# Transposing attention probabilities for two batches or four heads at once, and the value product in 64x64 tiles

## The chip, the cores and the metric

The kernel runs on one core of a Trainium2 chip. The metric is the device time of one execution in microseconds, as the median of several runs. Engines are called TensorE (matmuls and transposes), VectorE, ScalarE, GpSimd and SyncE (SP), which issues the transfers.

## What is computed

One layer of a decoder in float32 on 64 batches of 128 tokens with 128 features. First a causal linear attention with 16 heads of 64 is added to the input, then a cross-attention to 77 context tokens per batch, then a product with the signs of a 128x128 matrix. The change is in the cross-attention:

```python
lat = layernorm(layernorm(x), ln_l_w, ln_l_b)        # (64, 128, 128)
ctx = layernorm(context, ln_c_w, ln_c_b)             # (64, 77, 128)
q = (lat @ Wq).reshape(b, n, H, D).transpose(0, 2, 1, 3)      # H = 16, D = 64
k, v = jnp.split(ctx @ Wkv, 2, axis=-1)                       # each as (b, H, 77, D)
attn = jnp.clip(jnp.einsum('bhnd,bhsd->bhns', q, k) * scale, -11.0, 11.0)
attn = jax.nn.softmax(attn, axis=-1)
out = jnp.einsum('bhns,bhsd->bhnd', attn, v)
out = out.transpose(0, 2, 1, 3).reshape(b, n, INNER) @ Wo + bo
```

## The kernel before

The kernel has two stages, each a block of five instruction streams that run side by side and wait for one another only on semaphores. Each engine works through its own stream in the order in which it is written, so the order of the calls in the code is the order on the engine. The first stage is the linear attention; the second is the cross-attention with the last product. The change touches the second stage alone.

The second stage takes the 64 batches in 16 groups of GB = 4, and the 16 heads of a group in NQ = 4 quarters of QH = 4 heads. A quarter q of group g is step u = 4 g + q. Values that need more than the product's own precision are held as a high and a low part, and such a product is three matmuls (`three`, L1044). ScalarE makes the high part when it copies a result out of PSUM, VectorE subtracts it from the result to make the low part.

In step u TensorE does, in this order: `g_heads` for the next step (the keys' side of the scores, L1049, two heads at a time), `scores` for this step (L1109, two batches at a time), and then the rest for the step before: `pt_part` transposes the probabilities, `pv_part` multiplies them with the values, and `wo_step` (L1101) multiplies a result with the output matrix. In even quarters `wo_step` stands between the two halves of the transposes, in odd quarters it stands right after the first two `g_heads`, ahead of the scores. Work that comes once a group is set between: `v_step` (L1057) computes the values v for a third (j) of the group's context rows and for a half of the heads, six times a group; `ct_transposes`, `lt_transposes`, `ft_transposes`, `fin_transposes` and `ffn` are the layernorms' and the last product's.

ScalarE evicts and exponentiates: `exp_part` (L1255), `g_ev_part`, `pt_ev_part`, `ot_ev_step`, `v_ev` (all copies through L1236), `ct_hi_step`, `lat_hi_step` (L1276), `ft_hi_step`, `copy_over`. VectorE makes the low parts (`g_lo_part` L1379, `ot_lo_step` L1386, `lat_lo_step` L1370 and L1373, `ft_lo_step` L1411), and in `exp_sums` (L1394 to L1401) clips the exponentials, sums them and takes the reciprocal. `last_residual` (L1417) adds the last product to X. GpSimd multiplies the exponentials with the reciprocals in place (`divide`, L1023), and only then may TensorE transpose them.

PSUM has eight banks. P_S and P_S + 1 hold scores, and later the value product; P_PT and P_PT + 1 hold the transposed probabilities, and at other times a v_step's result (P_VB) or the tokens' transposes (P_TB). P_MISC is shared by seven uses in a group, in the order v0, v1, ct, v2, ft, ff, v3; each user waits on the semaphore misc2 until the one before has been read out, so v3 (the second `v_step` of quarter 3) waits for `last_residual`, which reads ff.

The values reach their place through memory moves. A `v_step` yields 102 or 103 of the 308 context rows, which do not end where a batch ends. ScalarE copies them to v_rows, and SP moves them to v2, where each batch's 77 keys begin at partition 0 (`move`, L979): twelve transfers a group. TensorE waits for them on v_in[0] in quarter 1 and on v_in[1] in quarter 3.

Of the kernel before, what the change touches and what calls it, by code (L numbers as in the profile page):

```python
# [5 lines left out]
def decoder_layer(nc, x, ctx_in, wq1, wk1, wv1, wo1, proj, lnl_w, lnl_b, lnc_w, lnc_b,  # L6
# [21 lines left out]
    NP = NH // 2  # L28
# [16 lines left out]
    with stack:  # L45
# [849 lines left out]
        with ExitStack() as pb:  # L895
# [12 lines left out]
            e = bsb("b_e", [128, 2, GB, QC])  # L908
            sums = bsb("b_sums", [128, GB * QH])
            rsum = bsb("b_rsum", [128, GB * QH, 1])  # L910
            pt = bsb("b_pt", [C, GB, QH, S])
            v2 = bsb("b_v2", [C, GB, NH, HD])

            NV = 3
            v_cut = [-(-GC * j // NV) for j in range(NV + 1)]
            VR = max(v_cut[j + 1] - v_cut[j] for j in range(NV))
            v_rows = bsb("b_v_rows", [VR, 2, NV, HALF])

            def v_segments(j):

                t, found = v_cut[j], []
                while t < v_cut[j + 1]:
                    n = min(v_cut[j + 1], (t // C + 1) * C) - t
                    found.append((t - v_cut[j], t // C, t % C, n))
                    t += n
                return found

            V_MOVES = 16 * sum(len(v_segments(j)) for j in range(NV))
            ot2_hi, ot2_lo = bsb("b_ot_hi", [128, 2, W], F32R), bsb("b_ot_lo", [128, 2, W], F32R)
# [16 lines left out]
            v2_mm = bsem("v2_mm")  # L946
            vb_ev = bsem("vb_ev")
# [20 lines left out]
            with nc.Block() as block:  # L968

                @block.sync  # L970
                def _(sp):
# [7 lines left out]
                    def move(half, j, staged, n):  # L979
                        sp.wait_ge(staged, n)  # L980
                        for r, b, c, k in v_segments(j):
                            sp.dma_start(v2[c:c + k, b, half * NP:(half + 1) * NP, :],
                                         v_rows[r:r + k, half, j, :].rearrange("r (h d) -> r h d", d=HD))\
                              .then_inc(v_in[half], 16)

                    def group(g, first, last):
                        def at(kind):
                            return m_use(g, first, last, kind) + 1

                        move(0, 2, misc2, at("v0"))  # L990
                        move(1, 0, misc2, at("v1"))
                        move(1, 1, vb_ev, 2 * g + 1)
                        move(1, 2, misc2, at("v2"))
                        if not last:
                            move(0, 0, vb_ev, 2 * g + 2)
                        if not first:
                            store(g - 1, m_use(g, first, last, "ff"))
                        if not last:
                            move(0, 1, misc2, at("v3"))
# [492 lines left out]
```

## Time and profile before

| what | value |
|---|---|
| median of 3 runs | 1392.16 us (1391.04 to 1392.52) |
| the profiled execution | 1390.72 us |
| its span (first to last instruction in the trace) | 1388.7 us |
| TensorE busy | 1346.1 us, 97% |
| VectorE busy | 1031.5 us, 74% |
| ScalarE busy | 1026.9 us, 74% |
| GpSimd busy | 439.9 us, 32% |

Busy time is the time in which an engine has at least one instruction at work. Matmuls are pipelined: one that takes 0.27 us can follow another after 0.06 us, so what a matmul costs is read from the distance of the starts, and a row with x8 merges eight of them. The second stage begins at about 696 us of the span.

### The profile page before, as it was taken

Reading aid. Unit: us, or ns where it says so; the run is one execution under the profiler, and the core shown is the slowest. Engines: PE = TensorE matmul, PEld = TensorE weight load, DVE = VectorE, ACT = ScalarE, POOL = GpSimd, SP = SyncE. Lnnn points to the kernel's source line nnn. Section 1 sums busy time; section 2 is a strip of 40 time slices with the busy share of each in tenths; the row PEclk is TensorE's granted clock in tenths of the full one; section 3 lists DMA queues with packets and bytes.
Section 4 is the critical chain, followed back from the end, with each engine's and each line's share of the span. In section 5 each row is a group of like instructions: output and inputs, shape, how many; then the busy total and the mean of one; then the engine's idle time right before and its main releaser. Section 6 shows DMA issues by size and latency. Waiting matters only on the chain.

```text
span 1388.7 us, 46833 instructions
## 1 busy us (share of the span) xinstructions
PE 1346.1 (97%) x18189; PEld 1146.5 (83%) x18189; DVE 1031.5 (74%) x2486; ACT 1026.9 (74%) x2066; POOL 439.9 (32%) x334
## 2 busy tenths in 40 slices
PE   8999999999999999999789999999999999999995
PEld 7778788877788878787578988988988988988984
DVE  5877777777777777777666777777777777777763
ACT  6777777777777777777467777777777777777773
POOL 2222222222222222222333334344334344334321
PEclk9999999999999999999989999999999999999998
DMA  9300000000000000000011110111110111110110
GB/s 235 86 3 0 0 0 0 0 0 0 0 0 0 0 0 0 0 0 1 2 32 32 38 38 24 44 38 39 37 38 24 44 38 39 37 38 24 44 39 22
DMA packets 35586, 35.95 MB, mean 26 GB/s; under 512 B 3739, under 2 KB 24155, under 8 KB 35547
## 3 DMA queue, kind: packets, MB, share of 16 engines
q1 hardware_dynamic: 35387, 35.37, 9.0%
q8 instruction: 28, 0.46, 0.1%
q14 instruction: 11, 0.09, 0.0%
q10 hardware_dynamic: 160, 0.03, 0.0%
HBM read 11.01 MB, written 4.19 MB: 11 GB/s over the span
## 4 chain that ended last, share of the span: by engine, by line
PE 47%; issue 1%; DVE 1%; ACT 1%; POOL 0%; POOLq 0%; ACTq 0%
PE PS L1045 10%; PE PS L1046 9%; PE PS L1047 9%; PE PS L1137 9%; PE PS L1128 8%; PE PS L1067 2%; PE PS L1097 1%; PE PS L1098 1%; PE PS L1075 0%; ACT b_e L1255 0%; DVE b_sums L1396 0%; POOL b_e L1023 0%; ACT b_g_hi L1236 0%; ACT b_pt L1236 0%; DVE b_e L1394 0%
## 5 line engine op out<-in xcount | busy, mean ns | idle before, releaser
L733 POOL TENSOR_TENSOR a_fq<-a_e_q,a_r_q 128x512 f32<-128x512 f32 x128 | 164.7, 1287 | 471.4 <-ACT a_e_q L609 471.4
L1023 POOL TENSOR_TENSOR b_e<-b_e,b_rsum 128x1232 f32<-128x1232 f32 x64 | 144.1, 2251 | 428.5 <-DVE b_rsum L1401 428.5
L606 ACT ACTIVATE a_r_q<-PS 128x512 f32<-128x512 f32 x128 | 76.7, 599 | 153.1 <-PE PS L351 153.1
L771 DVE TENSOR_TENSOR a_am<-PS,causal 128x512 f32<-128x512 f32 x256 | 164.4, 684 | 28.1 <-PE PS L423 28.1
L1236 ACT ACTIVATE b_pt<-PS 77x512 f32<-77x512 f32 x256 | 137.8, 590 | 41.0 <-PE PS L1128 40.4
L789 DVE TENSOR_TENSOR a_ot_lo<-PS,a_ot_hi 128x512 fp32r<-128x512 f32 x128 | 88.5, 692 | 98.1 <-ACT a_ot_hi L628 98.1
L431 PEld LDWEIGHTS PS<-a_v,a_am 64*64 64x64 f32 x6144 | 118.9, 134 | 47.6 <-issue 47.6
L431 PE MATMUL PS<-a_v,a_am 64*64 64x65 f32 x6144 | 142.9, 222 | 6.2 <-DVE a_on L784 2.9
L1379 DVE TENSOR_TENSOR b_g_lo<-PS,b_g_hi 128x308 fp32r<-128x308 f32 x256 | 112.5, 476 | 44.1 <-ACT b_g_hi L1236 43.4
L1386 DVE TENSOR_TENSOR b_ot_lo<-PS,b_ot_hi 128x512 fp32r<-128x512 f32 x128 | 82.4, 685 | 80.8 <-ACT b_ot_hi L1236 80.8
L1128 PE MATMUL PS<-ident,b_e 128*77 128x128 f32 x1024 | 133.2, 273 | 0.6 <-ACT b_pt L1236 0.6
L1137 PE MATMUL PS<-b_pt,b_v 77*64 77x128 f32 x2048 | 129.5, 277 | 0.7 <-ACT b_pt L1236 0.7
L1128 PEld LDWEIGHTS PS<-ident,b_e 128*77 128x77 f32 x1024 | 119.3, 147 | 9.5 <-issue 0.5
L1255 ACT ACTIVATE b_e<-PS 128x308 f32<-128x308 f32 x256 | 105.0, 428 | 26.8 <-PE PS L1047 25.6
L1137 PEld LDWEIGHTS PS<-b_pt,b_v 77*64 77x64 f32 x2048 | 110.1, 137 | 13.7 <-issue 12.6
L1236 ACT ACTIVATE b_g_hi<-PS 128x308 fp32r<-128x308 f32 x256 | 105.7, 430 | 7.9 <-PE PS L1047 7.1
L423 PE MATMUL PS<-a_fq,a_fk 64*64 64x128 f32 (+1 forms) x4096 | 109.9, 244 | 1.1 <-issue 1.1
L1236 ACT ACTIVATE b_ot_hi<-PS 128x512 fp32r<-128x512 f32 x128 | 69.6, 595 | 41.7 <-PE PS L1137 41.7
L423 PEld LDWEIGHTS PS<-a_fq,a_fk 64*64 64x64 f32 x4096 | 98.9, 134 | 1.5 <-issue 1.4
L1396 DVE TENSOR_REDUCE b_sums<-b_e 128x16 f32<-128x1232 f32 x64 | 91.9, 1436 | 2.2
L784 DVE TENSOR_TENSOR a_on<-PS,a_rden 128x512 f32<-128x512 f32 x128 | 88.5, 692 | 5.7
L766 DVE SCALAR_TENSOR_TENSOR a_fk<-a_e_k,a_r_k 128x512 f32<-128x512 f32 x128 | 87.5, 684 | 0.0
(198 smaller groups left out, 3563.3 us busy)
## 6 DMA issues: line engine op xcount, KB each, us to landing
b_v<-b_v_rows SPq DMA_DIRECT2D x64, 154.0 KB
b_v<-b_v_rows SPq DMA_DIRECT2D x32, 104.0 KB
b_v<-b_v_rows SPq DMA_DIRECT2D x32, 102.0 KB
CX<-in_ctx SPq DMA_DIRECT2D x1, 2464.0 KB
out_x<-X SPq DMA_DIRECT2D x16, 128.0 KB, 1.8
out_x<-X SPq DMA_DIRECT2D x32, 64.0 KB, 2.1
b_v<-b_v_rows SPq DMA_DIRECT2D x32, 52.0 KB
b_v<-b_v_rows SPq DMA_DIRECT2D x32, 50.0 KB
```

The costliest lines, as they stand in the source:

```text
L423: mm = pe.matmul(PS[S_HALVES[half], B_A + h, queries], fk[r, p % 2, keys], fq[r, p % 2, queries], start=True, stop=True)
L431: return pe.matmul(PS[S_HALVES[to], B_O + b % 2, at:at + HD + 1], am[S_HALVES[keys], p % 2, h, b, S_HALVES[queries]], v[S_HALVES[keys], b, ...
L733: pool.tensor_tensor(fq[:, p % 2], e_q[:], r_q[:], ALU.add).then_inc(fq_done, 1)
L771: dve.tensor_tensor(am[:, p % 2, j].rearrange("k (c e) s -> k c e s", e=2), PS[:, B_A + j, :].rearrange("k (c e s) -> k c e s", e=2, s=S), ...
L1023: pool.tensor_tensor(rows, rows, rsum[:].broadcast_to([128, GB * QH, C]), ALU.mult)\
L1045: pe.matmul(dst, w_hi, x_hi, start=start, stop=False)
L1046: pe.matmul(dst, w_hi, x_lo, start=False, stop=False)
L1047: return pe.matmul(dst, w_lo, x_hi, start=False, stop=stop)
L1128: mm = pe.transpose(PS[0:C, P_PT + b % 2, i * S:(i + 1) * S], e[:, q % 2, b, i * C:(i + 1) * C], ident)
L1137: mm = pe.matmul(PS[i * HD:(i + 1) * HD, P_S + pp, b * S:(b + 1) * S], v2[:, b, QH * q + 2 * pp + i, :], pt[:, b, 2 * pp + i, :], start=Tr ...
L1236: act.activation(dst, src, ACT.Copy).then_inc(done, 1)
L1379: dve.tensor_tensor(g_lo[:, q % 2, :, c], PS[:, P_G + i % 2, 0:GC].rearrange("p (b c) -> p b c", c=C), g_hi[:, q % 2, :, c].bitcast(F32), ...
```

## The change

The 77 keys of a batch are divided into 64 inner and 13 outer ones (the last 64 of an even batch and the first 64 of an odd one are inner, so the inner keys of a pair of batches lie side by side). One transpose of 128 columns then takes the inner keys of two batches for one head, and another takes the outer keys (13, filled with zeros to 16) of two batches and four heads. A quarter has 8 + 2 transposes instead of 16. The value product runs in tiles of 64 keys by 64 columns, four of which lie in the array at the same time; an inner pass over the 64 keys starts each sum and an outer pass over the 64 rows of outer keys completes it, where the values of a head stand in the 16 rows of that head and the rows of the other heads hold zeros.

The values follow the same division. A `v_step` with j = 0 now computes the 52 outer rows of the group, from copies of their columns that ScalarE makes (`cto_step`, four copies of 26 columns), and j = 1 and 2 compute the 128 inner rows of a pair, which ScalarE evicts straight to their place. Only the outer rows are moved by SP: 16 transfers of 13 rows for each half of the heads. GpSimd's divide no longer works in place: it writes inner and outer probabilities to pm and pl, in three instructions. On VectorE in quarter 3, `ft_lo_step` moves behind the sums and `lat_lo_step` ahead of `last_residual`; on TensorE `lt_transposes` moves ahead of the value product. `wo_step` waits for both halves of the value product's low part instead of one.

```diff
-            e = bsb("b_e", [128, 2, GB, QC])
+            e = bsb("b_e", [128, 2, 2, QH, 2, C])
...
+            KM, KL = 64, 16
+            KO = C - KM
+            INNER_KEYS = slice(KO, KO + 2 * KM)
+            T_HALVES = (slice(0, 64), slice(64, 128))
...
-                    def move(half, j, staged, n):
+                    def move(half, staged, n):
+
                         sp.wait_ge(staged, n)
-                        for r, b, c, k in v_segments(j):
-                            sp.dma_start(v2[c:c + k, b, half * NP:(half + 1) * NP, :],
-                                         v_rows[r:r + k, half, j, :].rearrange("r (h d) -> r h d", d=HD))\
-                              .then_inc(v_in[half], 16)
+                        for b in range(GB):
+                            for i in range(QH):
+                                to = (b % 2) * 64 + i * KL
+                                sp.dma_start(v2l[to:to + KO, b // 2, half * NP + i:(half + 1) * NP:QH, :],
+                                             v_outer[b * KO:(b + 1) * KO, half, i::QH, :]).then_inc(v_in[half], 16)
...
+                    def divide(u, q, begin):
...
                         pool.wait_ge(inverted, u + 1)
-                        pool.tensor_tensor(rows, rows, rsum[:].broadcast_to([128, GB * QH, C]), ALU.mult)\
-                            .then_inc(p_ready, 1)
+                        if not begin:
+                            pool.wait_ge(pt_mm, N_PT * (u - 1))
+                        pool.tensor_tensor(pm[:, q % 2].rearrange("s p i b c -> s (p i) b c"), keys,
+                                           factor.broadcast_to([128, 2 * QH, 2, KM]), ALU.mult).then_inc(p_ready, 1)
+                        for b in range(2):
+                            keys = both[:, :, KM + C:] if b else both[:, :, 0:KO]
+                            pool.tensor_tensor(pl[:, q % 2, :, b, :, 0:KO], keys.rearrange("s (p i) c -> s p i c", p=2),
+                                               factor[:, :, b].rearrange("s (p i) o -> s p i o", p=2)
+                                               .broadcast_to([128, 2, QH, KO]), ALU.mult).then_inc(p_ready, 1)
...
                     def wo_step(q, n):
                         for pp in range(2):
-                            pe.wait_ge(ot_ev, 2 * (n - 1) + pp + 1)
+                            pe.wait_ge(ot_ev, 2 * n)
...
-                    def pt_part(q, v, bs, begin):
+                    def pt_inner(q, v):
+
+                        pe.wait_ge(p_ready, 3 * (v + 1))
+                        for pair in range(2):
                             for i in range(QH):
-                                mm = pe.transpose(PS[0:C, P_PT + b % 2, i * S:(i + 1) * S],
-                                                  e[:, q % 2, b, i * C:(i + 1) * C], ident)
+                                mm = pe.transpose(PS[:, P_PT + pair, i * S:(i + 1) * S],
+                                                  pm[:, q % 2, pair, i].rearrange("s b c -> s (b c)"), ident)
                             mm.then_inc(pt_mm, 1)
...
+                    def pt_outer(q, v):
+
+                        pe.wait_ge(pt_ev, N_PT * v + 1)
+                        for pair in range(2):
+                            mm = pe.transpose(PS[:, P_PT, pair * S:(pair + 1) * S],
+                                              pl[:, q % 2, pair].rearrange("s b i c -> s (b i c)"), ident)
+                        mm.then_inc(pt_mm, 1)
+
+                    def pv_tiles(q, values, probabilities, begins, ends):
+
                         for pp in range(2):
-                            for b in bs:
-                                for i in range(2):
-                                    mm = pe.matmul(PS[i * HD:(i + 1) * HD, P_S + pp, b * S:(b + 1) * S],
-                                                   v2[:, b, QH * q + 2 * pp + i, :], pt[:, b, 2 * pp + i, :],
-                                                   start=True, stop=True)
...
+                            for pair in range(2):
+                                for r in range(2):
+                                    for i in range(2):
+                                        mm = pe.matmul(PS[T_HALVES[i], P_S + r, (2 * pp + pair) * S:(2 * pp + pair + 1) * S],
+                                                       values[T_HALVES[r], pair, QH * q + 2 * pp + i, :],
+                                                       probabilities(T_HALVES[r], pair, 2 * pp + i),
+                                                       start=begins and pp + pair == 0, stop=ends and pp + pair == 2)
+                                    if ends and pp + pair == 2:
+                                        mm.then_inc(pv_mm, 1)
+
+                    def pv_step(q, v):
+                        pe.wait_ge(pt_ev, N_PT * v + 2)
+                        pe.sem_inc(pv_begun, 1)
+                        pv_tiles(q, v2m, lambda r, pair, i: ptm[r, pair, i, :], True, False)
+                        pe.wait_ge(pt_ev, N_PT * v + 3)
+                        pe.sem_inc(pv_begun, 1)
+                        pv_tiles(q, v2l, lambda r, pair, i: ptl[r, pair, :], False, True)
...
+                                pt_outer((q - 1) % NQ, u - 1)
+                            if q == 3 and not last:
+                                pe.wait_ge(pt_ev, N_PT * (u - 1) + 2)
+                                lt_transposes(g + 2)
...
-                                pv_part((q - 1) % NQ, u - 1, (0, 1))
+                                pv_step((q - 1) % NQ, u - 1)
...
                             if q == 3 and not last:
-                                pe.wait_ge(pt_ev, GB * u)
-                                lt_transposes(g + 2)
-                            if previous:
-                                pv_part((q - 1) % NQ, u - 1, (2, 3))
-                            if q == 3 and not last:
+                                pe.wait_ge(cto_done, 4 * (g + 2))
                                 v_step(0, 0, ctn_hi, ctn_lo, None)
                                 v_step(1, 0, ctn_hi, ctn_lo, at("v3"))
...
+                    def cto_step():
+
+                        for to, ct in ((cto_hi, ctn_hi), (cto_lo, ctn_lo)):
+                            keys = ct[:].bitcast(F32).rearrange("d (p k) -> d p k", p=2)
+                            for b in range(2):
+                                act.activation(to[:].rearrange("d (p b k) -> d p b k", p=2, b=2)[:, :, b, :],
+                                               keys[:, :, KM + C:] if b else keys[:, :, 0:KO], ACT.Copy).then_inc(cto_done, 1)
...
+                    def pt_inner_ev(v):
+                        for pair in range(2):
+                            act.wait_ge(pt_mm, N_PT * v + pair + 1)
+                            copy(ptm[:, pair], PS[:, P_PT + pair, :].rearrange("c (h s) -> c h s", s=S), pt_ev)
+
+                    def pt_outer_ev(v):
+                        act.wait_ge(pt_mm, N_PT * (v + 1))
+                        copy(ptl[:], PS[:, P_PT, 0:2 * S].rearrange("c (p s) -> c p s", s=S), pt_ev)
...
                             if q == 3 and not last:
                                 act.wait_ge(ctn_ready, g + 2)
+                                cto_step()
                                 copy_over()
                                 lat_hi_step(g + 2)
...
-                            if q == 3 and not first:
-                                ft_lo_step(g)
                             if q == 2 and not last:
                                 ct_lo_step(g + 2, m_use(g, first, last, "ct"))
                             exp_sums(u, q)
                             if q == 3 and not first:
-                                last_residual(g - 1, g)
+                                ft_lo_step(g)
                             if q == 3 and not last:
                                 lat_lo_step(g + 2)
+                            if q == 3 and not first:
+                                last_residual(g - 1, g)
```

## Rows read from the trace of the kernel before

**Rows 1.** Stretch 800 to 1000 us: busy PE, PEld, DVE, ACT, POOL; clock, DMA, GB/s

```profile
800.00:1000.00 200.00, 200.00 (x1719) 179.92 (x1718) 151.55 (x387) 152.57 (x326) 76.23 (x52) 1.00 0.12 37
```

**Rows 2.** Chain of waits, 1000 to 1100 us (start us, us, what)

```profile
by line: PE PS L1045 21.4%; PE PS L1046 19.2%; PE PS L1047 19.2%; PE PS L1137 17.6%; PE PS L1128 16.8%; PE PS L1067 3.1%; PE PS L1097 1.2%; PE PS L1098 0.9%; PE PS L1075 0.8%
...
1005.85 0.87 PE PS L1128 x8
...
1015.19 0.87 PE PS L1128 x8
...
1025.90 0.87 PE PS L1128 x8
...
1036.81 0.87 PE PS L1128 x8
...
1047.51 0.87 PE PS L1128 x8
```

**Rows 3.** Timeline of TensorE, quarter 3's second v_step, then quarter 0 (start us, us, what)

```profile
1032.45 0.39 PE L1045 MATMUL PS<-wv_hi,b_ctn_hi 128*103 128x512 f32 x1
...
1036.64 1.03 PE L1128 MATMUL PS<-ident,b_e 128*77 128x128 f32 x8
1037.44 0.48 PE L1045 MATMUL PS<-b_ot_hi,wo_hi 128*128 128x512 f32 x1
...
1038.92 1.03 PE L1128 MATMUL PS<-ident,b_e 128*77 128x128 f32 x8
1039.89 1.97 PE L1137 MATMUL PS<-b_pt,b_v 77*64 77x128 f32 x32
1041.78 0.48 PE L1045 MATMUL PS<-wv_hi,b_ct_hi 128*102 128x512 f32 x1
```

**Rows 4.** Timeline of TensorE in the first stage, its 64x64 tiles

```profile
329.65 0.70 PE L431 MATMUL PS<-a_v,a_am 64*64 64x65 f32 x32
330.17 0.85 PE L423 MATMUL PS<-a_fq,a_fk 64*64 64x128 f32 x32
330.83 0.41 PE L431 MATMUL PS<-a_v,a_am 64*64 64x65 f32 x16
```

**Rows 5.** Timeline of ScalarE, quarter 3 (two rows) and quarter 0

```profile
1026.38 1.08 ACT L1236 ACTIVATE b_pt<-PS 77x512 f32<-77x512 f32 x2
...
1030.75 0.78 ACT L1276 ACTIVATE b_lat_hi<-PS,lnl_b_sb,lnl_w_sb 128x512 fp32r<-128x512 f32 x1 [1.14 <-PE PS L1067]
...
1041.46 1.09 ACT L1236 ACTIVATE b_ot_hi<-PS 128x512 fp32r<-128x512 f32 x2 [0.83 <-PE PS L1137]
```

**Rows 6.** Instructions by form, 760 to 1360 us (busy us, mean ns, idle before)

```profile
L1023 POOL TENSOR_TENSOR b_e<-b_e,b_rsum 128x1232 f32<-128x1232 f32 x58 | 130.6, 2251 | 370.5 <-DVE b_rsum L1401 370.5
L1236 ACT ACTIVATE b_pt<-PS 77x512 f32<-77x512 f32 x230 | 123.8, 590 | 35.2 <-PE PS L1128 34.7
...
L1236 ACT ACTIVATE b_g_hi<-PS 128x308 fp32r<-128x308 f32 x228 | 94.2, 430 | 4.7 <-PE PS L1047 4.0
```

**Rows 7.** Timeline of VectorE: quarter 2, quarter 3, quarter 0, and after quarter 1

```profile
1018.98 0.25 DVE L1401 RECIPROCAL b_rsum<-b_sums 128x16 f32<-128x16 f32 x1
...
1031.05 0.63 DVE L1417 TENSOR_TENSOR X<-PS,X 128x512 f32 x1
1031.59 0.75 DVE L1370 SCALAR_TENSOR_TENSOR PS<-PS,lnl_w_sb,b_lat_hi 128x512 f32<-128x512 f32 x1
...
1033.04 1.28 DVE L1386 TENSOR_TENSOR b_ot_lo<-PS,b_ot_hi 128x512 fp32r<-128x512 f32 x2
...
1042.09 1.29 DVE L1386 TENSOR_TENSOR b_ot_lo<-PS,b_ot_hi 128x512 fp32r<-128x512 f32 x2 [2.00 <-ACT b_ot_hi L1236]
...
1052.09 1.29 DVE L1386 TENSOR_TENSOR b_ot_lo<-PS,b_ot_hi 128x512 fp32r<-128x512 f32 x2 [1.52 <-ACT b_ot_hi L1236]
```

**Rows 8.** SP's transfers of the values, and landing of the stores (ns min/median/max; KB, us)

```profile
L982 SPq DMA_DIRECT2D b_v<-b_v_rows x172: 687/781/881, 761.8 to 1355.6; - x172
...
out_x<-X SPq DMA_DIRECT2D x28, 64.0 KB, 2.2
```

More of the change, by code:

```diff
@@ L1033, in group @@
                                 norm_power(pool, norm_ffn, g - 1)
-                            divide(NQ * g + q, q)
+                            divide(NQ * g + q, q, first and q < 2)
+                    pool.memset(v2l[:], 0.0).then_inc(v2l_zeroed, 1)
+                    pool.memset(pl[:], 0.0).then_inc(v2l_zeroed, 1)
+                    pool.wait_ge(v2l_zeroed, 2)
                     group(0, True, False)
@@ L1060, in v_step @@
                             pe.wait_ge(misc2, i)
-                        s, c = slice(v_cut[j], v_cut[j + 1]), slice(half * HALF, (half + 1) * HALF)
-                        three(PS[0:v_cut[j + 1] - v_cut[j], P_VB if i is None else P_MISC, :], hi[:, s], lo[:, s],
-                              wv2_hi[:, c], wv2_lo[:, c]).then_inc(v2_mm, 1)
+                        c = slice(half * HALF, (half + 1) * HALF)
+                        bank = P_VB if i is None else P_MISC
+                        if j:
+                            mm = three(PS[:, bank, :], v_keys(hi, j), v_keys(lo, j), wv2_hi[:, c], wv2_lo[:, c])
+                        else:
+                            mm = three(PS[0:GB * KO, bank, :], cto_hi[:], cto_lo[:], wv2_hi[:, c], wv2_lo[:, c])
+                        mm.then_inc(v2_mm, 1)
                     def four_transposes(bank, src, done):
@@ L1175, in group @@
                                         pe.wait_ge(res_done, g)
-                                pt_part((q - 1) % NQ, u - 1, (0, 1), first and q == 1)
+                                pt_inner((q - 1) % NQ, u - 1)
                             if q == 3 and not first:
@@ L1215, in _ @@
                     pe.wait_ge(ctn_ready, 1)
+                    g_heads(0, range(QH), ctn_hi, ctn_lo, 0)
+                    pe.wait_ge(cto_done, 4)
                     v_step(0, 0, ctn_hi, ctn_lo, 1)
-                    g_heads(0, range(QH), ctn_hi, ctn_lo, 0)
                     v_step(1, 0, ctn_hi, ctn_lo, 2)
@@ L1248, in v_ev @@
                         act.wait_ge(v2_mm, n)
-                        r = slice(0, v_cut[j + 1] - v_cut[j])
-                        copy(v_rows[r, half, j, :], PS[r, bank, :], done)
+                        h = slice(half * NP, (half + 1) * NP)
+                        to = v2m[:, j - 1, h, :] if j else v_outer[:, half, :, :]
+                        copy(to, PS[0:2 * KM if j else GB * KO, bank, :].rearrange("c (h d) -> c h d", d=HD), done)
                     def exp_part(q, u, bs):
@@ L1336, in _ @@
                     act.wait_ge(ctn_ready, 1)
+                    cto_step()
+                    g_ev_part(0, 0, range(QH))
+                    v_ev(0, 0, 1, P_MISC, misc2)
                     copy_over()
-                    v_ev(0, 0, 1, P_MISC, misc2)
-                    g_ev_part(0, 0, range(QH))
                     v_ev(1, 0, 2, P_MISC, misc2)
@@ L1345, in _ @@
                     group(NG - 1, False, True)
-                    pt_ev_part(NQ * NG - 1, range(GB))
+                    pt_inner_ev(NQ * NG - 1)
+                    pt_outer_ev(NQ * NG - 1)
                     ot_ev_step(NQ * NG - 1)
```

99 lines of the change are left out of this document (43 added, 56 removed).

## The prediction

> **What bounds the kernel now.** I read the busy time by stretches first (look for the engine without gaps), then the chain of waits (which engine its pieces name), then the timelines of single engines over one group (who starts right after whom), and last the durations by form. In the second stage TensorE is busy without a gap, at full clock, while VectorE and ScalarE have about a quarter of the time free [rows 1]. The chain of waits says the same in another way: over 100 us every piece of it is TensorE, 17.6% in the value product (L1137) and 16.8% in the transposes of the probabilities (L1128) [rows 2]. So time taken from TensorE is gained until another chain closes. The same rows give the rhythm. The first transposes of a quarter end the phase of g_heads and scores; call their start T1 (quarter q = 1), T2, T3, T0. From T1 to T2 are 9.34 us, T2 to T3 10.71, T3 to T0 10.91, T0 to T1 10.70: a group takes 41.66 us (1047.51 - 1005.85), 16 groups some 667 us [rows 2]. The chain notes a start 0.17 us after the timeline's (1036.81 and 1036.64), which the differences do not feel.
>
> One quarter in TensorE's timeline (q = 0): eight transposes 0.80 us, wo_step 1.48, eight transposes 0.97, 32 value matmuls 1.89, then v_step [rows 3]. Together 5.14; the other 5.56 of the 10.70 are v_step and the next quarter's head.
>
> **What TensorE saves.** A transpose is 0.109 us (0.87 / 8) [rows 2]. Sixteen become 8 + 2. A value matmul now takes 0.059 us (1.89 / 32), two of them side by side [rows 3]. There are still 32 in a quarter (2 passes x 2 x 2 x 2 x 2), but of 64x64, four side by side. The first stage runs such tiles: 32 of them, half with 128 and half with 64 columns, in 0.66 us [rows 4]; per column 128-wide tiles then cost 0.0275 each, 16 of them 0.43 us. The first stage also has the same sem_inc between two blocks of tiles, and 0.66 us is so little above the tiles' own time that I charge nothing for it. So the quarter becomes 0.80 + 1.48 + 0.32 (two transposes and the 0.10 that the second eight now pay on entry) + 0.86 = 3.46 instead of 5.14: 1.68 us saved, 6.7 a group, 107 in all, if TensorE never waits. The v_steps keep their 512 columns and so their time; how many rows come out changes nothing in it.
>
> **Where TensorE will wait.** A shorter quarter leaves less time for evictions, so I walk the four quarters with the waits of the diff. Prices: a ScalarE eviction of 512 columns follows another by 0.49 us and ends 0.59 after its start (two are 1.08); one of 308 columns takes 0.43 [rows 5, 6]. The new 256-column one lies between nothing and 0.59; I take 0.39, on the line through 308 and 512. ScalarE starts about 0.2 after the last issue of what it reads, and a woken engine about 0.05 after the releaser's end.
>
> *q = 0.* The outer transposes start at T0 + 2.28 and end issuing at 2.50; their eviction is done at 3.09. The inner pass ends at 3.03, so the outer one starts at 3.14 and ends at 3.57. Now both heads' banks finish together, and wo_step waits for both. From the product's end that takes 0.15 to ScalarE's start, 0.63 to VectorE's start (1042.09 - 1041.46) and 1.29 for two subtractions: 2.1 [rows 5, 7]. So wo_step can start at 5.7; TensorE is there at 3.57 + 0.79 + 0.84 = 5.20 (v_step; six matmuls of 308). It waits 0.5. T1 is then 5.70 + 3.93 = 9.63: 1.07 saved.
>
> *q = 1.* Only v_step (0.77) lies between the transposes, and ScalarE evicts it before the outer probabilities: inner pair 0.64 to 1.72, v 1.77, outer 2.26 to 2.65. The inner pass ends at 2.32, the outer starts at 2.70: 0.38 lost. The quarter that follows has no early wo_step. 1.68 - 0.38 = 1.30 saved.
>
> *q = 2.* As q = 0, but VectorE is now late: from the end of the subtractions after q = 1 (1053.38) to that of the reciprocal (1019.23 + 41.66) it has 7.5 us of work in one piece, and the reciprocal ends now 4.2 us after T2 (1019.23 - 1015.02) [rows 2, 7]. With T2 earlier by more than that chain, it ends at T2 + 4.65, the two subtractions at 5.94, wo_step starts at 6.0: T3 is T2 + 9.93, 0.78 saved.
>
> *q = 3.* Here the order on VectorE changes: lat_lo now stands ahead of last_residual. last_residual frees the bank that the second v_step (j = 1) needs, and lat_lo waits for lat_hi, which ScalarE does after two inner evictions, ft_hi, the outer eviction, the four new copies of cto_step and copy_over. In the trace last_residual ran at 1031.05, ahead of lat_lo, and that v_step started at 1032.45, T3 + 6.71, without a wait [rows 3, 7]. After the change: ScalarE begins at T3 + 0.64 [rows 2, 5]; three evictions 1.47, outer 0.34, four copies of 26 columns, copy_over 0.75, so lat_hi at 3.2 + the copies. A copy of 26 columns is in no row: between nothing and the 0.43 of 308 columns [rows 6]; by columns plus the fixed share that 308 and 512 leave (about 0.14) I take 0.16, 0.63 for four. lat_hi then starts at 3.85, lat_lo 0.84 later (1030.75 to 1031.59), takes 1.45 (to 1033.04), last_residual 0.63: v_step may start at 6.85 [rows 5, 7]. T0 follows at 10.95. Nothing is saved; TensorE stands still for more than a microsecond.
>
> ft_lo moves behind the sums, so ffn waits some 0.5, inside that same standstill. What the move takes off the divide's path is worth nothing, as the divide was not late.
>
> **What is hidden.** The divide becomes 1024 + 2 x 104 columns in three instructions instead of 1232 in one of 2.25 us [rows 6]; 1.87 by columns, and each small one between 0.19 and, at worst, a whole 1.0. It starts at 3.2 to 4.65 after T and so is done by 8.6 at the worst, against the next T at 8.0 to 11; where it starts latest (q = 2) the next T is at 9.9. Hidden at both ends of its bound. The moves of v: 32 DMAs a group instead of 12, all on SP's queue. One holds the queue for 0.78 us (0.69 to 0.88), landing takes about 2.2 [rows 8]. Half 0 can start when v_step (j = 0) is evicted, T3 + 6.35, and is needed at T1 + 1.9, 10.95 + 9.63 + 1.9 - 6.35 = 16.1 later; 16 x 0.78 + 2.2 = 14.7 fits, by 1.4. Half 1 has more than 17 us. At the start of the stage the window is shorter, and I charge 2 us once, with 1 for the reordered prologue.
>
> **Sum.** 1.07 + 1.30 + 0.78 - 0.04 = 3.1 us a group, 16 groups 50, less the 3 at the start: 47. The profiled execution took 1390.72, 1.4 below the median, so 1343.7 and against the median 1345; I say 1346. Unknowns: cto_step between 0 and 1.7 a group (-10 to +18 us), the outer eviction between 0.1 less and 0.2 more in each of three quarters (-5 to +10). That makes 1331 to 1374 for this case.
>
> **Rivals.**
> *TensorE alone counts* (chance 0.11). If wo_step and lat_hi find their operands earlier than I read, all 1.68 a quarter stays: 1390.7 - 107 = 1284; with half of the waits about 1315. For it: VectorE's work of 31.6 us and ScalarE's 31.8 a group (0.758 and 0.763 of 41.66) [rows 1] would fit into 35 us. Against: the order of the waits in q = 3, which no free capacity changes. The Trainium skill (TensorEngine Tiling (Array Packing), PSUM Bottleneck) warns that tiles speed up TensorE and not the evacuation, which may become the limit. Taken as a matter of capacity, the rows just named say that it does not and the sum would be the 1284; taken as an order of waits it is my forecast.
>
> *The moves come late* (0.16). A move of 13 rows in pieces of 256 B is not in the trace; only its neighbours are, with 0.69 to 0.88 us on the queue. At 0.87 the window of 16.1 is used up; every 0.1 above costs 1.6 us a group at the wait for v_in in q = 1. At 0.95 the gain shrinks to about 25 us, 1367. From 1.06 on the group is as long as before, and at 1.2 it is 2 us longer: 1425. That is the way to a slower kernel. For it: pieces of an eighth of the length. Against: the same row covers transfers from 50 to 154 KB with little spread. I give 0.10 to the smaller gain, 0.06 to no gain or a loss.
>
> *The tiles do not run four abreast* (0.05), as when the two passes over one bank hold each other up: 32 at 0.059 are 1.89, a quarter saves 0.65 on TensorE, and less than the waits cost in q = 0 and q = 3: about 1385. Against it: [rows 4].
>
> The forecast itself has 0.68.
>
> **How the numbers follow.** The predicted time is the likeliest case's, 1346. The range takes its own bounds (1331 to 1374), half of the first rival's on the low side and the smaller loss of the second on the high side: 1318 to 1380. What a measurement can tell from no change here is about 0.2%, 3 us. Faster: 0.68 + 0.11 + 0.10 + 0.02 = 0.91; same 0.03; slower 0.06.
>
> **What would show it.** Right: value matmuls as 64*64 at about 27 ns, 0.43 us a pass; per group some 38.6 us; idle TensorE of 0.5 us before wo_step, released by b_ot_lo, and of over 1 us in q = 3 ahead of the second v_step of 128 rows, released by last_residual; b_lat_lo ahead of it on VectorE, waiting for b_lat_hi. Wrong: a wait of TensorE for a DMA in q = 1, SP's instructions of 0.9 us and more, tiles at 59 ns, or a group at 35 us without gaps.

## Result and profile after

The changed kernel takes 1385.76 us (median of 7 runs, 1380.33 to 1388.81), the kernel before 1392.36 us (median of 7, 1390.63 to 1393.27): a ratio of 0.9944 with a 95% interval of 0.9928 to 0.9959. It is faster, by 0.56%; 1346 was forecast, with 1318 as the low end and 1380 as the high end, so the gain is some 7 us where 46 were expected. The profiled execution of the changed kernel has a span of 1384.0 us. Its first stage, whose code is the same, ended 5.2 us later than in the profile of before (700.99 against 695.79, lost in the loads of the first 50 us), so stages are compared and not spans: the second stage went from 692.9 to 683.0 us. In a second profile of the changed kernel, further down, the first stage ended at 695.7; over all profiles of changed code it ended between 695.3 and 703.1, and why is not shown.

Busy time by stretch (columns as in [rows 1]), kernel after:

```profile
800.00:1000.00 200.00, 195.12 (x2261) 170.79 (x2263) 162.41 (x399) 144.47 (x335) 82.55 (x92) 1.00 0.05 12
```

TensorE, without a gap in [rows 1], now stands still for 2.4% of the time, ScalarE has less to do (144 instead of 153 us) and VectorE more (162 instead of 152). The chain of waits of after over one group, 1000 to 1050 us:

```profile
1006.85 0.87 PE PS L1146 x8
...
1008.63 1.93 PE PS L1164 x64
...
1015.58 0.87 PE PS L1146 x8
...
1026.16 0.45 PE PS L1146 x4
...
1037.05 0.87 PE PS L1146 x8
...
1041.47 0.61 ACT b_ot_hi L1276
...
1042.71 0.69 DVE b_ot_lo L1443
1043.45 0.51 PE PS L1056
...
1047.66 0.87 PE PS L1146 x8
```

The L1146 rows answer to the L1128 rows of [rows 2] and give the new quarters:

| quarter | before | forecast | after |
|---|---|---|---|
| T1 to T2 | 9.34 | 8.04 | 8.73 |
| T2 to T3 | 10.71 | 9.93 | 10.58 |
| T3 to T0 | 10.91 | 10.95 | 10.89 |
| T0 to T1 | 10.70 | 9.63 | 10.61 |
| group | 41.66 | 38.55 | 40.81 |

The value product is the piece "L1164 x64", 1.93 us. Before it was "L1137 x32", 1.89 us [rows 3]. So its cost has hardly moved (0.04 more), although the forecast took 1 us off it. TensorE's timeline of after, the stretch of [rows 3] (the second v_step of quarter 3, then quarter 0 up to `wo_step`):

```profile
1032.53 0.50 PE L1056 MATMUL PS<-wv_hi,b_ctn_hi 128*128 128x512 f32 x1 [0.45 <-DVE X L1474]
...
1036.89 1.03 PE L1146 MATMUL PS<-ident,b_pm 128*128 128x128 f32 x8
...
1039.15 0.38 PE L1154 MATMUL PS<-ident,b_pl 128*128 128x128 f32 x2
1039.46 1.10 PE L1164 MATMUL PS<-b_ptm,b_v2m 64*64 64x128 f32 x32
1040.39 1.05 PE L1164 MATMUL PS<-b_ptl,b_v2l 64*64 64x128 f32 x32
1041.37 0.50 PE L1056 MATMUL PS<-wv_hi,b_ct_hi 128*128 128x512 f32 x1
...
1043.45 0.51 PE L1056 MATMUL PS<-b_ot_hi,wo_hi 128*128 128x512 f32 x1 [0.26 <-DVE b_ot_lo L1443]
```

Each of the two passes has 32 instructions and takes 0.93 and 0.98 us; an instruction costs 29 to 31 ns. The forecast had 16 of 27 ns in a pass. The two waits in brackets are those that it named. By form over 760 to 1360 us (busy us, mean ns, idle before), kernel after:

```profile
L1164 PE MATMUL PS<-b_ptm,b_v2m 64*64 64x128 f32 x1888 | 65.2, 276 | 0.4 <-ACT b_ptm L1276 0.3
...
L1164 PE MATMUL PS<-b_ptl,b_v2l 64*64 64x128 f32 x1888 | 62.5, 270 | 0.0
...
L1030 POOL TENSOR_TENSOR b_pl<-b_e,b_rsum 128x104 f32<-128x104 f32 x118 | 41.6, 374 | 0.0
...
L1276 ACT ACTIVATE b_ptl<-PS 128x256 f32<-128x256 f32 x59 | 22.7, 384 | 27.8 <-PE PS L1154 27.8
```

59 outer evictions (the last row, one a quarter) stand for 59 quarters: 1888 / 59 = 32 instructions of each pass in a quarter. The code of a pass (`pv_tiles`) loops 2 x 2 x 2 x 2 times: 16 matmuls. One float32 matmul of the code is thus two instructions in the trace. The same view of before has

```profile
L1137 PE MATMUL PS<-b_pt,b_v 77*64 77x128 f32 x1830 | 115.8, 277 | 0.0
```

which over some 58 quarters is 32 a quarter for the 2 x 4 x 2 = 16 matmuls of `pv_part`.

### The profile page after: what moved, and what is told of

It is laid out like the page before. It is cut to its first block and busy times, and to the rows that moved or that the text cites. A ratio compares the mean times of both kernels' runs of the same rounds, so it can differ in the third digit from the quotient of the medians.

```text
span 1384.0 us, 50872 instructions
## 1 busy us (share of the span) xinstructions
PE 1318.5 (95%) x19853; PEld 1106.2 (80%) x19853; DVE 1050.2 (76%) x2486; ACT 984.5 (71%) x2066; POOL 463.2 (33%) x464
## 3 DMA queue, kind: packets, MB, share of 16 engines
HBM read 11.01 MB, written 4.19 MB: 11 GB/s over the span
## 5 line engine op out<-in xcount | busy, mean ns | idle before, releaser
L1026 POOL TENSOR_TENSOR b_pm<-b_e,b_rsum 128x1024 f32<-128x1024 f32 x64 | 122.4, 1913 | 380.1 <-DVE b_rsum L1458 380.1
L1436 DVE TENSOR_TENSOR b_g_lo<-PS,b_g_hi 128x308 fp32r<-128x308 f32 x256 | 112.2, 475 | 25.8 <-ACT b_g_hi L1276 23.9
L423 PE MATMUL PS<-a_fq,a_fk 64*64 64x64 f32 (+1 forms) x4096 | 109.7, 244 | 3.3 <-issue 3.3
L423 PEld LDWEIGHTS PS<-a_fq,a_fk 64*64 64x64 f32 x4096 | 99.0, 134 | 3.6 <-issue 3.5
L609 ACT ACTIVATE a_e_q<-a_e_q 128x512 f32<-128x512 f32 x128 | 80.9, 632 | 4.1
L628 ACT ACTIVATE a_ot_hi<-PS 128x512 fp32r<-128x512 f32 x128 | 75.4, 589 | 11.7 <-PE PS L482 11.7
L1056 PE MATMUL PS<-b_g_hi,b_lat_hi 128*128 128x308 f32 x256 | 79.2, 309 | 1.9 <-DVE b_lat_lo L1430 1.7
L616 ACT ACTIVATE a_e_k<-PS 128x512 f32<-128x512 f32 x128 | 77.7, 607 | 0.0
L1057 PE MATMUL PS<-b_g_lo,b_lat_hi 128*128 128x308 f32 x256 | 77.7, 304 | 0.0
```

Of the source, the lines that this page charges most:

```text
L423: mm = pe.matmul(PS[S_HALVES[half], B_A + h, queries], fk[r, p % 2, keys], fq[r, p % 2, queries], start=True, stop=True)
L1026: pool.tensor_tensor(pm[:, q % 2].rearrange("s p i b c -> s (p i) b c"), keys, factor.broadcast_to([128, 2 * QH, 2, KM]), ALU.mult).then_i ...
L1056: pe.matmul(dst, w_hi, x_hi, start=start, stop=False)
L1057: pe.matmul(dst, w_hi, x_lo, start=False, stop=False)
L1436: dve.tensor_tensor(g_lo[:, q % 2, :, c], PS[:, P_G + i % 2, 0:GC].rearrange("p (b c) -> p b c", c=C), g_hi[:, q % 2, :, c].bitcast(F32), ...
```

## The experiments

Three theories were open. **A**: the product's count was wrong by a factor of two, and with it corrected the waits of the forecast give the measured time. **B**: the sizes of the forecast hold for one pass (0.43 us), and it is the second pass over the same bank that takes the rest. **C**: ScalarE and VectorE have no time left, so that a shorter TensorE gains nothing. What A says of the waits (before `wo_step`, and in quarter 3) and of the six transposes was then tried one by one. All ratios are to the kernel before, timed beside the run; differences below some 0.2% are not told apart.

**Inner pass alone.** The outer product pass is left out, so the 13 outer keys are missing from the result.

```diff
-                        pv_tiles(q, v2m, lambda r, pair, i: ptm[r, pair, i, :], True, False)
+                        pv_tiles(q, v2m, lambda r, pair, i: ptm[r, pair, i, :], True, True)
...
-                        pv_tiles(q, v2l, lambda r, pair, i: ptl[r, pair, :], False, True)
```

> The outer pass of the value product is left out (no outer keys reach the result); its transposes and evictions stay. Theory A (a float32 matmul of the code is two instructions in the trace, so a pass is 32 instructions and 0.95 us, and the two passes cost what the old product did): the product falls from 1.92 to about 0.97 us; quarters 0, 1 and 2 lose up to 0.95 us each, quarter 3, which waits for last_residual, nothing; 2 to 2.8 us a group, 1343 to 1353 us. Theory B (the two passes hold each other up, a pass alone takes 0.43 us): product 0.45 to 0.5 us. Theory C (the group is bound by ScalarE's and VectorE's work, not by TensorE): the time stays within 5 us of 1386.

Measured: 1378.84 us, ratio 0.9898 (0.9882 to 0.9915). One pass alone takes 1.04 us for 32 instructions in the chain. B, which had 0.45 to 0.5, is refuted and A's count confirmed, but the time that A gave was missed by 26 us or more. T0 to T1 and T1 to T2 became 0.9 shorter each, as they should (9.72 and 7.85); T2 to T3 became 2.3 longer (12.86) and T3 to T0 stayed (10.82). The group is 41.25 us, longer than the 40.81 of the changed kernel, although a pass less is computed; the second stage is shorter (some 681 us) mainly by its first two groups, where the long quarter does not occur yet. TensorE's timeline there, kernel without the outer pass:

```profile
1013.71 0.30 PE L1058 MATMUL PS<-b_ctn_hi,m_lo 128*128 128x308 f32 x1
1015.86 0.50 PE L1056 MATMUL PS<-b_ot_hi,wo_hi 128*128 128x512 f32 x1 [1.84 <-DVE b_ot_lo L1442]
...
1016.94 0.63 PE L1057 MATMUL PS<-b_ot_lo,wo_hi 128*128 128x512 f32 x1
1017.36 0.63 PE L1058 MATMUL PS<-b_ot_hi,wo_lo 128*128 128x512 f32 x1
...
1019.33 0.46 PE L1056 MATMUL PS<-b_ctn_hi,m_hi 128*128 128x308 f32 x1
1019.59 0.46 PE L1057 MATMUL PS<-b_ctn_lo,m_hi 128*128 128x308 f32 x1
```

Two things came together. VectorE was late: two of its small instructions took 1.0 us each (last section), the reciprocal ended 6.1 us after T2 (the forecast had 4.65), and `wo_step` waited 1.84 us. Behind that wait the starts of 512-column matmuls are 0.42 us apart instead of 0.23, and those of 308 columns 0.26 instead of 0.14: the lower level of the clock. That stretch by windows (columns as in [rows 1]), and ahead of it one from the group before:

```profile
976.10:980.10 4.00, 3.95 (x24) 3.69 (x25) 2.19 (x7) 1.77 (x5) 2.55 (x4) 1.00 0.03 5
1015.80:1021.40 5.60, 5.54 (x24) 5.13 (x25) 2.49 (x9) 1.89 (x5) 2.55 (x4) 0.70 0.02 4
```

From the start of `wo_step` to the next transposes are 5.59 us (1021.45 - 1015.86), 1.57 more than the 4.02 of quarter 2 in after (1026.00 - 1021.98). The group before shows the two things apart: TensorE stood still for 2.0 us there too (974.02 + 0.14 to 976.15), but the granted clock stayed at 1.00, and T2 to T3 took 11.29. Of the thirteen groups with that standstill two are so (11.29 and 11.27), in eleven the clock fell (12.85 to 12.89). So the late `wo_step` alone makes the quarter 0.7 longer than in after, and the lower clock another 1.6.

**`wo_step` by the half that is ready.** The same products, as twelve matmuls of 256 columns instead of six of 512, those of the first bank's columns first; each half waits for its own bank's eviction only.

```diff
-                        for pp in range(2):
-                            pe.wait_ge(ot_ev, 2 * n)
...
+                        for r in range(2):
+                            pe.wait_ge(ot_ev, 2 * (n - 1) + r + 1)
+                            for pp in range(2):
```

> wo_step works on the columns of one bank at a time (twelve matmuls of 256 columns instead of six of 512), so that it starts when the first of the two subtractions is done. Theory A (TensorE's wait of about 0.55 us before wo_step in quarters 1 and 3 comes from both banks finishing together and wo_step needing both): the two waits go, 0.9 to 1.1 us a group, 1369 to 1373 us. Theory C (the engines behind it are full): the wait moves elsewhere, 1382 us or more. Rival D (256 columns are too few to hide the weight loads): wo_step takes over 1.6 us instead of 1.4 and the time is 1386 or more.

Measured: 1367.51 us, ratio 0.9812 (0.9795 to 0.9829); the group 39.82 us. Chain of waits, 1001 to 1042 us, T0 and T1:

```profile
1031.63 0.87 PE PS L1148 x8
...
1041.76 0.33 PE PS L1148 x3
```

From T1 on the quarters are 8.74, 10.12, 10.83 and 10.13: the two quarters with a late `wo_step` (q = 0 and q = 2; the expectation counts the same waits by the step that they stand in, 1 and 3) each give back 0.46 to 0.48, the others stay within 0.06. The time lies 1.5 us below A's range. The wait for both banks cost what the walk said, 0.5 in q = 0 and, with the product that ends later than forecast, 0.5 in q = 2.

**lat_hi first.** In quarter 3 ScalarE runs `lat_hi_step` ahead of `cto_step` and `copy_over`.

```diff
+                                lat_hi_step(g + 2)
                                 cto_step()
                                 copy_over()
-                                lat_hi_step(g + 2)
```

> In quarter 3 ScalarE does lat_hi ahead of cto_step and copy_over. Theory A (the second v_step of quarter 3 waits for last_residual, which stands behind lat_lo, which waits for lat_hi): lat_hi starts 1.0 us earlier, lat_lo 0.4 us earlier (VectorE is busy until then), and the wait of about 0.6 us shrinks to 0.2: 0.4 us a group, about 1380 us. Rival: v_step (j = 0) then waits for cto_done or the next g_heads for copy_over, and nothing is gained, 1384 to 1388 us.

Measured: 1376.65 us, ratio 0.9881 (0.9865 to 0.9898); the group 40.42, T3 to T0 10.52 instead of 10.89. The copies that stand ahead of lat_hi cost the quarter 0.37, about the 0.4 that was expected.

**Both.** The two edits together.

> The last two edits together. Theory A: the gains add, 1.3 to 1.5 us a group, 1362 to 1367 us, faster than both kernels. Theory C: no more than the better of the two, 1370 us or more.

Measured: 1360.03 us, ratio 0.9773 (0.9754 to 0.9792), the fastest version with the whole computation and 2 us below the range expected for it; the group 39.46 (1033.90 to 1073.36). Busy time by stretch:

```profile
800.00:1000.00 200.00, 199.34 (x2458) 182.72 (x2450) 164.99 (x408) 147.73 (x344) 88.87 (x98) 1.00 0.05 12
```

TensorE has hardly a gap left, and the group is 2.20 us shorter than before: most of what the six transposes are worth in four quarters (6 x 0.109 x 4 = 2.6). The two gains add up (0.99 and 0.39; together 1.35), and theory C is refuted as a general limit.

**The changed kernel again**, beside the next three.

> The changed kernel once more, beside the next runs: between 1380 and 1388 us; the group in the second stage 40.8 us as before, whatever the whole takes, since the executions of the changed kernel differ in the load phase of the first stage.

Measured: 1382.34 us, ratio 0.9930 (0.9911 to 0.9949); the group 40.79 and the second stage 682.5 us, as in the first profile.

**The old kernel with ten transposes.** In the kernel before, batches 2 and 3 transpose one head of four, so most of their probabilities are left over from another transpose. All else stays, ScalarE's evictions too.

```diff
-                            for i in range(QH):
+                            for i in range(QH if b < 2 else 1):
```

> The kernel before, with 10 of its 16 transposes a quarter (of batches 2 and 3 only the first head; the other heads then take stale probabilities): what the transposes alone are worth with the old order of waits. Theory A (six transposes are 0.65 us of TensorE in every quarter, and the old order has no wait that would take them back): 2.6 us a group less, 39.1 us, 1349 to 1354 us. Theory C (the other engines are full at 40.8 us a group): 1378 us or more. In between: ScalarE's evictions of 512 columns, four a quarter, come too slowly for the shorter quarter, 1355 to 1370 us.

Measured: 1378.72 us, ratio 0.9886 (0.9868 to 0.9903); the group 40.72, so 0.94 shorter and not 2.6. A missed this. The time lies where C had it, but not for C's reason: over 800 to 1000 us ScalarE and VectorE are each busy for 157 of 200 us, so neither is full. The chain of that kernel in the quarter from 1044.14, where nothing was gained (9.31 us, before 9.34):

```profile
1044.14 0.87 PE PS L1128 x8
...
1045.74 0.42 ACT b_v_rows L1236
...
1046.23 1.07 ACT b_pt L1236 x2
...
1047.35 1.09 PE PS L1137 x16
```

From the waits of that kernel, 760 to 1340 us (us in total, times, longest):

```profile
PEld PS L1137 <- ACT b_pt L1236: 15.1, 43, 0.6
...
PEld PS L1128 <- ACT b_pt L1236: 8.1, 29, 0.3
```

TensorE is through its shorter work earlier and waits for the second pair of ScalarE's 512-column evictions: of the 2.6 us a group 1.7 are lost, and the two rows, waits of TensorE's weight loads for these evictions, come to 23.2 us in some 14 groups, 1.6 a group. The changed order has two of 512 and one of 256 in a quarter, and no such wait in quarter 1 ("0.4" us in all before L1164 in the list by form above): there it keeps 0.61 of the 0.65, and the old order 0.03. Over the whole group the changed kernel nevertheless keeps no more than this one, 0.85 against 0.94, because this one gains 0.43 in q = 0 and in q = 2 (10.28 and 10.27), where the changed kernel waits before `wo_step`. The Trainium skill says that tiling speeds up TensorE but not the evacuation of PSUM, and that the copy may then become the limit (TensorEngine Tiling (Array Packing), PSUM Bottleneck). In this run TensorE's work was cut and not tiled, but the trace agrees: with the evictions left as they were, TensorE waits for them for most of what was cut.

**The residual first again.** `last_residual` is put ahead of `lat_lo` again, the order of before.

```diff
-                            if q == 3 and not last:
-                                lat_lo_step(g + 2)
                             if q == 3 and not first:
                                 last_residual(g - 1, g)
+                            if q == 3 and not last:
+                                lat_lo_step(g + 2)
```

> The changed kernel with last_residual ahead of lat_lo again on VectorE, as it was before the change. Theory A, from the trace of the changed kernel: the second v_step starts 0.5 us earlier, but lat_lo and with it the low parts of the value product end 0.9 us later, so that the scores of quarter 0 wait 0.3 to 0.5 us: within 0.15 us a group of the changed kernel, within 3 us in all. Rival (only the v_step's wait counts): 0.5 us a group, 7 us less.

Measured: 1384.36 us, ratio 0.9934 (0.9920 to 0.9948), the same as the changed kernel's 0.9930; the group 40.91, T3 to T0 11.02. The second v_step starts earlier now, at T3 + 6.16 (1027.31 - 1021.15) instead of 6.53, but TensorE waits further on, at the scores, for b_ot_lo, which ends behind lat_lo at 1029.90; the quarter is 0.13 longer, in every group of the steady state. So the order of the two gains nothing either way: whichever comes second is needed just as much by what follows. What did shorten this quarter is lat_hi's place on ScalarE (the third experiment).

**Inner pass alone, with both edits.** The fourth experiment without the outer keys.

> The outer pass left out, as in the first experiment, together with wo_step by halves and lat_hi first. Theory E (that experiment gained nothing because in quarter 2 wo_step waited for VectorE's low parts, behind the sums, and the granted clock fell in that wait): with wo_step waiting for one half only the wait is under 1.3 us and the clock stays at full, quarters 0 and 1 gain 0.95 us over the run with both edits, quarter 2 gains 0.3 to 0.9: 36.5 to 37.5 us a group, 1320 to 1335 us. Rival C (VectorE's chain holds the group at 39 us or more whatever TensorE does): 1355 us or more.

Measured: 1341.88 us, ratio 0.9629 (0.9614 to 0.9645); the group 38.39. The granted clock of the stretch is 1.00, as the expectation had it once the long wait is gone, but the time lies above its 1335: a pass less should have brought the group from 39.46 to 36.5 to 37.5, and brought it to 38.39. T0 to T1 and T1 to T2 gain 0.88 and 0.7 (9.25 and 8.0), T3 to T0 stays (10.46), and T2 to T3, which was to gain 0.3 or more, is 0.6 longer (10.7 against 10.12), at full clock. By windows:

```profile
800.00:1000.00 200.00, 187.76 (x1845) 169.09 (x1844) 176.94 (x421) 150.13 (x350) 89.67 (x99) 1.00 0.05 12
```

VectorE is busy for 177 of 200 us, and its sums (9.4%), g_lo (6.0%) and e (4.7%) stand in the chain of 1000 to 1092 us; TensorE is down to 188. So the clock was only a part of what the first experiment lost in quarter 2: VectorE's lateness there is left.

## Why the prediction was wrong

**The step that failed: "32 matmuls" of the value product at 0.0275, 1.89 down to 0.86.** I took the 32 of the trace's row for the 32 matmuls of the new code. The row's 32 were 16 matmuls of the code; the new code has 32, which are 64 instructions. The product measures 1.93 and saves nothing. The row of the first stage that gave me the price could have warned: its x32 of L423 [rows 4] stands for the 4 x 2 x 2 = 16 matmuls of `scores`. The Trainium skill says that true float32 takes four passes through the array (FP8 and Floating Point Precision, TensorE Precision Notes); by it the product is passes x columns x matmuls / tiles abreast, an estimate of 4 x 128 x 16 / 2 = 4096 column steps before and 4 x 128 x 32 / 4 = 4096 after. The trace agrees that the two are nearly the same: 1.89 and 1.93 us. Twice the tiles abreast were paid for with twice the matmuls.

**With that one number corrected, the rest of the working gives the measured time.** This sum was made after the result. q = 0: the product ends at 2.60 + 1.92 = T0 + 4.5, `wo_step` can start 2.1 later, and T1 follows at 6.6 + 3.93 = 10.53 (measured 10.61). q = 1: 9.34 less 0.65 for the transposes plus 0.03, with no wait for the longer inner pass, 8.72 (8.73). q = 2: `wo_step` is bound by the product now and not by VectorE, 10.53 (10.58). q = 3: 10.95 (10.89). Together 40.73, measured 40.81. The forecast's group was 38.55: 2.18 x 16 = 35 us of the miss. The rest of it is small: 1346 + 35 = 1381, against 1382 and 1386 measured.

**Tiles four abreast:** right. 29 to 31 ns an instruction, where two abreast it was 59. The rival that had them at 59 gave about 1385, nearly the measured time, and for a false reason: its tiles were slow, the real ones are fast and twice as many.

**The six transposes:** right in size, 0.65 a quarter, and TensorE's whole saving is 0.62 a quarter, as the product takes 0.03 more. The changed kernel keeps 0.61 of it in q = 1 and 0.09, 0.13 and 0.02 in q = 0, 2 and 3, where waits take it: together 0.85 a group. The second and third experiments give the waits back and get 0.99 and 0.39. The old kernel with six transposes a quarter less, and nothing else changed, gained 0.94: the change with all its parts keeps no more than that.

**The waits:** before `wo_step` forecast at 0.5 (q = 0). In after TensorE's last matmul before it starts at 1042.88 and takes 0.14; `wo_step` starts at 1043.45: 0.43. In quarter 3 TensorE waits where it was forecast to, but for 0.6 us instead of over 1, as the longer product fills the rest; first ScalarE's timeline, then VectorE's, kernel after:

```profile
1028.35 0.36 ACT L1288 ACTIVATE b_cto_hi<-b_ctn_hi 128x26 fp32r<-128x26 f32 x2
1028.57 0.36 ACT L1288 ACTIVATE b_cto_lo<-b_ctn_lo 128x26 fp32r<-128x26 f32 x2
...
1029.51 0.79 ACT L1330 ACTIVATE b_lat_hi<-PS,lnl_b_sb,lnl_w_sb 128x512 fp32r<-128x512 f32 x1
```

```profile
1030.33 0.76 DVE L1427 SCALAR_TENSOR_TENSOR PS<-PS,lnl_w_sb,b_lat_hi 128x512 f32<-128x512 f32 x1 [0.47 <-ACT b_lat_hi L1330]
1031.12 0.75 DVE L1430 TENSOR_SCALAR b_lat_lo<-PS,lnl_b_sb 128x512 fp32r<-128x512 f32 x1
1031.79 0.68 DVE L1474 TENSOR_TENSOR X<-PS,X 128x512 f32 x1
```

`lat_hi` runs up to 1030.30, `lat_lo` waits 0.47 for it, and the residual that frees the bank comes last, where it stood first in [rows 7]. The v_step starts at T3 + 6.53 (1032.53 - 1026.00; forecast 6.85) and the rest of the quarter takes 4.36 (forecast 4.10, where [rows 3] have 1036.64 - 1032.45 = 4.19): two small misses that cancel by luck. The forecast blamed the order of lat_lo and last_residual for this quarter; the seventh experiment took that order back and gained nothing, so it is one of two chains of nearly the same length. The estimates of unseen sizes were near: a pair of the 26-column copies follows the other by 0.22, so 0.11 each (I took 0.16); the 256-column eviction takes 0.384 (0.39).

**What was to be hidden, is.** The divide's small parts take 374 ns each (between 0.19 and 1.0) and TensorE waits for one of them, once in the stage, for 0.4. The moves keep up in the steady state; at the start of the stage they set the time of the first product, chain of waits from 690 us:

```profile
709.47 1.03 SPq L989
...
722.84 1.94 DMA b_v2l<-b_v_outer
...
724.87 1.98 PE PS L1164 x64
```

Sixteen transfers, 0.83 us each after the first two (within [rows 8]), and a landing of 1.94: the first product starts 23.9 us after the stage, 22.3 before, so 1.6 later where I charged 2. The rival of late moves did not come, but it was nearer than reckoned: the price of 0.78 is how long one transfer runs, and what counts on a queue is the distance of the starts, 0.86 in the steady state (1032.73 to 1045.66 for sixteen). Sixteen and a landing take 15.7 instead of 14.7, and fit into the 16.6 that there are by 1.0.

**A second miss lay behind the first.** The first experiment is nearly the case that I had costed: one pass of 32 instructions, 1.04 us where I had 0.86, and the waits of the changed order. It took 1379 and not 1346. Quarter by quarter, forecast and measured: q = 0 9.63 and 9.72; q = 1 8.04 and 7.85; q = 3 10.95 and 10.82; q = 2 9.93 and 12.86. The whole difference is q = 2, where I had VectorE's reciprocal at T2 + 4.65 from durations of before, and it came at 6.06: two small instructions took 1.0 us each instead of 0.17, and behind the long wait TensorE's clock fell, in eleven of thirteen groups. At full clock the quarter takes 11.28 there, still 1.35 above the forecast. So even if the product had cost as little as forecast, the forecast would have been too low. I saw that VectorE sets this quarter, and took its instructions' times as fixed. That the two slow instructions made it late is read from the trace and was not tried by itself. In the changed kernel itself the reciprocal ends at T2 + 5.08 (1020.25 + 0.25 - 1015.42), which the longer product covers: that this miss does not show in the measured time is luck.

## What to carry to other kernels

Before a matmul is priced from a row, count the rows against the loops of the code that made them: in float32 one matmul is two instructions, and a price per row times a count from the code is wrong by two (a transpose is one: eight in the code, x8 in the row). When an operand is cut to fit more tiles abreast, compare matmuls x columns / tiles abreast before and after; here it was the same number. And a saving on the busiest engine is kept only where no wait closes behind it: ask of each consumer whether it can start on the half that is ready, as here 1.0 us a group came from splitting `wo_step` by banks and 0.4 from one instruction's place in ScalarE's order.

## What the runs showed of the hardware

**Small instructions of VectorE wait for GpSimd.** Kernel after, VectorE's and GpSimd's timelines:

```profile
1015.05 0.90 DVE L92 TENSOR_SCALAR b_mean_ffn<-m_sum 128x4 f32<-128x4 f32 x1
...
1036.60 0.17 DVE L92 TENSOR_SCALAR b_mean_ctx<-m_sum 77x4 f32<-77x4 f32 x1
...
1045.43 0.94 DVE L92 TENSOR_SCALAR b_mean_lat<-m_sum 128x4 f32<-128x4 f32 x1
```

```profile
1014.85 1.07 POOL L174 TENSOR_TENSOR b_ln_x<-b_ln_x,b_factor_lat 128x512 f32<-128x512 f32 x1
...
1045.31 1.04 POOL L174 TENSOR_TENSOR b_cn<-b_cn,b_factor_ctx 77x512 f32<-77x512 f32 x1
```

The instruction of four columns takes 0.17 us where GpSimd is idle (1036.60) and 0.90 to 0.94 where it starts inside a GpSimd instruction, and ends when that one ends (1015.95 and 1015.92; 1046.37 and 1046.35). It is so throughout: from 760 to 1340 us the 26 instructions of this line (L92) that start inside a GpSimd instruction take 0.90 to 0.96 and end within 0.03 after it, the other 14 take 0.17. In the kernel before, all three took 0.17, but an instruction just ahead of them met the end of a GpSimd instruction (1013.36 + 1.04 = 1014.40) and was held until then:

```profile
1014.15 0.27 DVE L88 TENSOR_TENSOR m_sum<-st 128x4 f32<-128x4 f32 x1
```

Which of the changes moved the two engines' instructions together was not taken apart. In after this is hidden; in the first experiment it happened twice in a row, inside GpSimd's instructions of 1007.85 to 1008.89 and 1009.03 to 1010.07, in the quarter that lost 2.3 us:

```profile
1007.88 1.03 DVE L88 TENSOR_TENSOR m_sum<-st 128x4 f32<-128x4 f32 x1
...
1009.09 1.00 DVE L92 TENSOR_SCALAR b_mean_ffn<-m_sum 128x4 f32<-128x4 f32 x1
...
1014.40 0.25 DVE L1457 RECIPROCAL b_rsum<-b_sums 128x16 f32<-128x16 f32 x1
1014.57 1.23 DVE L1442 TENSOR_TENSOR b_ot_lo<-PS,b_ot_hi 128x512 fp32r<-128x512 f32 x2
```

The Trainium skill (SBUF — State Buffer, Who interferes with whom) describes a pair of ports that VectorE and GpSimd share and that one of them holds for a whole instruction, taken by VectorE's instructions with two SBUF inputs and by forms such as tensor_scalar that can use both ports. The trace agrees for the two forms above; b_ot_lo, which has one of its inputs in PSUM, takes 1.29 us inside GpSimd's divide (1020.63, 1042.11) as [rows 7] has it.

**TensorE's clock.** In the first experiment TensorE stood still for 2.0 us before `wo_step` (from 1013.71 + 0.14 to 1015.86), and from 1016.9 to about 1020.1 it ran at 1.2 GHz, the lower of its two levels: the spacings above, and 0.70 as the mean granted clock of the stretch. In after the longest such gap is 0.6 us (from 1031.68 + 0.23 to 1032.53) and the granted clock stays at 1.00; in the eighth experiment, with a gap of 1.3 us before `wo_step` (1.16 in its row), it stays at 1.00 too. A standstill of 2.0 us was not followed by the lower level each time: in two of the first experiment's thirteen such groups the clock stayed, and what decides is not shown. Where it fell, it cost 1.6 us, on top of the wait.
